# Graph message passing on one core: one gathered tile in sixteen is fetched row by row from SP's queue

## The chip, the cores and the metric

The kernel runs on one core of a Trainium2 chip. The metric is the device time of one execution in microseconds. The kernel before takes 2113.94 us, the median of 3 runs (2111.53 to 2115.44).

## The reference

There are 6250 nodes with 256 features each (64 scalars and 64 vectors of three) and 200000 edges, sorted by their destination. Every edge takes the projected features of its source node, multiplies them by weights that a small network makes from the edge's 16 radial numbers, and by its 4 harmonics, and adds the result to its destination node:

```python
up0 = h0 @ W_up0;  up1 = einsum('ncx,cd->ndx', h1, W_up1)
r = silu(silu(silu(edge_rbf @ M1) @ M2) @ M3);  tpw = (r @ M4).reshape(-1, 4, C)
x0 = up0[snd];  x1 = up1[snd]                      # the gather: 200000 rows of 1 KB
m0e = tpw[:, 0] * x0 * sh0 + tpw[:, 3] * (x1 . sh1) / sqrt(3)
m1e = tpw[:, 1] * x0 * sh1 + tpw[:, 2] * x1 * sh0
msg0, msg1 = segment_sum(m0e, rcv), segment_sum(m1e, rcv)
# then node work: linear layers, a polynomial, norms over the nodes, a residual and a layer norm
```

## The kernel before, in words

A first stage projects all nodes and writes them as rows of 256 floats (1 KB) to a table `up_rows` in DRAM. The edge stage then works on groups of 1024 edges, which are eight tiles of 128: 196 groups, of which 195 are full and the last has three tiles, 1563 tiles in all. Four groups make a round, since there are four slots for the inputs and for the gathered rows (`X0` to `X3`). Each slot is used again once the products of the group that lay in it are done.

For each group g with slot u = g mod 4:
- SP (`near` block of `@block.sync`) waits until the products of group g - 4 are done (`prod_done`), then issues three transfers in `load_edges` (lines 193 to 195): the source indices `idx` (128 x 8 int32), the radial numbers `rbf` and the harmonics `sh`.
- POOL waits for the loads and for the slot, then issues one indirect DMA for each tile (line 474), which gathers 128 rows of `up_rows` by the indices.
- PE and ACT run the small network of the next group, layer by layer (lines 490, 495, 500 and 601), and PE makes the weights `tpw_ps` (line 513).
- DVE waits for all gathers of the group (`gathered`), then makes the products in four banks of two tiles, three instructions for each bank (lines 664 and 668), and also the one-hot matrices `hot` and `shift` (lines 640 to 651).
- PE sums the products of the group before (lines 534 and 537), and DVE adds them to the nodes (line 678); it reads the place from a register load (line 674).
- From round `node_from` on, one tile of node work is done in each round beside the edges (`NodeWork`), with buffers `b0` and, in the tail alone, `b1`.

`run_steps` orders this for every engine: the first two rounds are written out, then a loop over rounds (line 106), a round written out, a second loop with the node work (line 111), and the last round written out. Within a round the four steps are written out. `Path` (line 78) reads one value, the check of whether the fast edge stage fits, and line 85 is the place of the second path's branches. `clear` (line 97) marks on a semaphore of its own that a wait has been passed. The engines' streams are in order; what is issued on SP's queue is started one after the other.

Of the kernel before, what the change touches and what calls it, by code (L numbers as in the profile page):

```python
# [9 lines left out]
I32 = mybir.dt.int32  # L10
BF16 = mybir.dt.bfloat16

P = 128
# [24 lines left out]
class Shapes:  # L38


    def __init__(self, nodes, edges):
        self.nodes = nodes
        self.edges = edges
        self.tiles = -(-(nodes + REACH) // (2 * P))
        self.half = self.tiles * P
        self.rows = 2 * self.half
        self.groups = SLOTS * (-(-edges // (GE * SLOTS)))
        self.edge_tiles = self.groups * TG
        self.padded_edges = self.groups * GE
# [48 lines left out]


def run_steps(engine, step, sz, extra):  # L100


    last = sz.rounds - 1
    for g in range(2 * SLOTS):
        step(g // SLOTS, g % SLOTS, None)
    with engine.Fori(2, sz.node_from) as i:  # L106
        for u in range(SLOTS):
            step(i, u, None)
    for u in range(SLOTS):
        step(sz.node_from, u, 0)  # L110
    with engine.Fori(sz.node_from + 1, last) as i:
        for u in range(SLOTS):
            step(i, u, i - sz.node_from)
    for u in range(SLOTS):
        step(last, u, last - sz.node_from)
    for g in range(sz.groups, sz.groups + extra):
        step(g // SLOTS, g % SLOTS, None)

# [29 lines left out]

def build(nc, x_cm, src_idx, dst_pt, dst_rows, first_dst, sh_in, rbf_in, w_up_dram, table_dram, out, sz):

    G = sz.groups
    with ExitStack() as top:
# [232 lines left out]
        with nc.Block() as block:  # L385
            path = Path(misfit)
            node = NodeWork(nc, top, sz, x, sums, parts)
            edges_near(nc, block, path, sz, up_dram, load_edges, idx, sh, rbf, loaded, parts, lane_row, rel, strip_at,
                       base_i, sums, node)
# [6 lines left out]
def edges_near(nc, block, path, sz, up_dram, load_edges, idx, sh, rbf, loaded, parts, lane_row, rel, strip_at, base_i,  # L396
               sums, node):
# [12 lines left out]
    with ExitStack() as ctx:  # L410
# [37 lines left out]
        shift_done, shifted, added = sem("shift_done"), sem("shifted"), sem("added")  # L448
        gathers_cleared = sem("gathers_cleared")

        n_in = 3

        @block.sync
        def _(sp):
            def step(i, u, k):
                g = SLOTS * i + u
                if isinstance(g, int) and g < SLOTS:
                    return
                at_least(sp, prod_done, BANKS * (g - SLOTS + 1))
                load_edges(sp, g, u)  # L460

            with path.fast(sp):
                run_steps(sp, step, sz, 0)
                sp.wait_ge(added, G)

        @block.gpsimd
        def _(pool):
            def step(i, u, k):
# [12 lines left out]

        @block.tensor
        def _(pe):
# [67 lines left out]

            def step(i, u, k):
                g = SLOTS * i + u
                static = isinstance(g, int)
                ni, nu = slot_of(i, u, 1)
                ahead = not (static and g + 1 >= G)
                here = not (static and g >= G)
                if ahead:
                    layer1(ni, nu)
                if not (static and g < 2):  # L560
                    to_nodes(g - 2, u % 2)
                if here:
                    layer4(g, u, 0)
                if ahead:
# [29 lines left out]
        def _(act):  # L594
# [12 lines left out]

            def step(i, u, k):
                g = SLOTS * i + u
# [24 lines left out]
        def _(dve):  # L634
# [19 lines left out]

            def products(g, i, u, b):
                n = tiles_of(g, b)
                if n == 0:
                    return
                t = slice(first_tile(b), first_tile(b) + n)
# [4 lines left out]
                nc.vector.tensor_tensor(prod[u % 2][:, t, 0::7, :], tpw_ps[b][:, 0:n, 0::3, :],  # L664
                                        X[u][:, t, 0:C].unsqueeze(2).to_broadcast([P, n, 2, C]), ALU.mult)
                x1 = X[u][:, t, C:F].rearrange("p t (k c) -> p t k c", k=3)
# [12 lines left out]

            def step(i, u, k):  # L680
                g = SLOTS * i + u
# [7 lines left out]
                if here:  # L689
                    for b in range(BANKS):  # L690
                        products(g, i, u, b)
                        if k is not None and u in (1, 2):
                            node.contract(dve, k, 0, acc, BANKS * (u - 1) + b)
# [20 lines left out]
def edges_any(nc, block, path, sz, up_dram, sums_dram, dst_pt, dst_rows, load_edges, idx, sh, rbf, loaded, parts,  # L714
# [7 lines left out]
    with ExitStack() as ctx:  # L722
# [61 lines left out]

        n_in = 3

# [400 lines left out]
class NodeWork:  # L1187
# [3 lines left out]
    def __init__(self, nc, ctx, sz, x, sums, parts):  # L1191
# [382 lines left out]
```

## Time and profile before

| what | value |
|---|---|
| median of 3 runs | 2113.94 us |
| the profiled execution's own time | 2110.47 us |
| its span (first to last instruction) | 2108.7 us |
| PE busy, share of the span | 1838.0 us, 87% |
| DVE busy | 1488.7 us, 71% |
| ACT busy | 536.4 us, 25% |
| POOL busy | 1489.8 us, 71% |
| mean of what the DMA engines moved | 116 GB/s |

The span is the time from the first to the last instruction of one profiled execution. Busy time of an engine leaves out register, branch, semaphore and DMA-issuing instructions, so SP has none, though it issues DMAs. In the groups, `SPq` or `DVEq` is the sequencer of that engine, where those instructions run. "issue" is a wait for nothing that the profile shows.

### The profile page before, as it was taken

The numbers are of one execution on the slowest core, as the hardware profiler recorded it, in microseconds if no ns is written. First come the engines' busy times: TensorE is split into PE (matmuls) and PEld (weight loads), VectorE is DVE, ScalarE is ACT, GpSimd is POOL, SyncE is SP. The second block draws the span as 40 slices with busy tenths as digits, with TensorE's granted clock in tenths as the row PEclk, the third lists the DMA queues.
The fourth block names the chain that finished last, engine by engine and source line by source line (L and its number), as shares of the span: only waits on it lengthen the run. The fifth ranks groups of instructions, "written<-read, shape, count | busy, mean of one in ns | idle before, by whom it ended". The sixth has DMA issues, their size and how long they took to land.

```text
span 2108.7 us, 52002 instructions
## 1 busy us (share of the span) xinstructions
PE 1838.0 (87%) x18510; PEld 1016.4 (48%) x18510; DVE 1488.7 (71%) x3639; ACT 536.4 (25%) x1056; POOL 1489.8 (71%) x1572
## 2 busy tenths in 40 slices
PE   5988898888888888888889999999999999999955
PEld 5444444444444444444445555555555555555533
DVE  4567666666666666666667877777777777777748
ACT  2222222222222222222222222222222222222227
POOL 2777777777777777777777777777777777777700
PEclk9899999999999999999999999999999999999975
DMA  8344444444444444444444444444444444444303
GB/s 300 109 115 114 114 113 113 113 115 113 113 114 113 113 114 115 113 113 113 115 114 114 114 114 113 113 115 113 113 113 115 113 114 113 113 113 113 112 15 125
DMA packets 161584, 244.47 MB, mean 116 GB/s; under 512 B 85280, under 2 KB 104864, under 8 KB 161536
## 3 DMA queue, kind: packets, MB, share of 16 engines
q0 software_dynamic: 75024, 204.97, 34.0%
q1 hardware_dynamic: 79904, 32.36, 5.9%
q10 hardware_dynamic: 6608, 6.55, 0.9%
q8 instruction: 24, 0.39, 0.1%
q14 instruction: 24, 0.20, 0.0%
HBM read 230.64 MB, written 13.11 MB: 116 GB/s over the span
## 4 chain that ended last, share of the span: by engine, by line
POOL 67%; issue 24%; DVE 2%; ACT 2%; PE 2%; POOLq 1%; DMA 0%; DVEq 0%; ACTq 0%
POOL near_X L474 67%; ACT fin_y L1416 1%; DVE near_prod L668 1%; DMA near_X<-up_rows,idx 0%; POOLq L92 0%; PE near_tpw_ps L513 0%; DVE fin_z L1464 0%; PE near_hid_ps L500 0%; PE near_hid_ps L490 0%; PE near_hid_ps L495 0%; DVE fin_bn L1474 0%; POOLq L97 0%; POOLq L106 0%; DVE fin_z L1458 0%; ACT fin_squares L1393 0%
## 5 line engine op out<-in xcount | busy, mean ns | idle before, releaser
L474 POOL DMA_INDIRECT near_X<-up_rows,idx x1563 | 1478.1, 946 | 516.6 <-issue 514.2
L668 DVE TENSOR_TENSOR near_prod<-near_tpw_ps,near_X 128x384 f32<-128x384 f32 x1564 | 790.2, 546 | 0.0
L664 DVE TENSOR_TENSOR near_prod<-near_tpw_ps,near_X 128x256 f32<-128x256 f32 x782 | 325.6, 416 | 526.9 <-DMA near_X<-up_rows,idx 515.1
L601 ACT ACTIVATE near_hid<-near_hid_ps 128x512 f32<-128x512 f32 x588 | 351.1, 597 | 1083.4 <-PE near_hid_ps L500 570.0
L513 PE MATMUL near_tpw_ps<-table,near_hid 64*128 64x256 f32 x3136 | 454.5, 408 | 0.0
L534 PE MATMUL near_sum_ps<-near_prod,near_hot 128*24 128x256 f32 x3130 | 250.4, 391 | 196.5 <-DVE sums L678 196.4
L513 PEld LDWEIGHTS near_tpw_ps<-table,near_hid 64*128 64x128 f32 x3136 | 275.6, 189 | 198.5 <-issue 149.9
L537 PE MATMUL near_sum_ps<-near_prod,near_hot 128*24 128x128 f32 x9378 | 338.7, 277 | 0.0
L537 PEld LDWEIGHTS near_sum_ps<-near_prod,near_hot 128*24 128x24 f32 x9378 | 277.9, 104 | 69.2 <-issue 2.3
L534 PEld LDWEIGHTS near_sum_ps<-near_prod,near_hot 128*24 128x24 f32 x3130 | 60.6, 101 | 415.6 <-issue 391.7
L500 PE MATMUL near_hid_ps<-near_hid,table 128*128 128x512 f32 x392 | 236.2, 686 | 1.4 <-ACT near_hid L601 1.4
L490 PE MATMUL near_hid_ps<-rbf,table 32*128 32x512 f32 x392 | 221.5, 645 | 6.9 <-issue 6.2
L495 PE MATMUL near_hid_ps<-near_hid,table 128*128 128x512 f32 x392 | 222.5, 650 | 0.7 <-ACT near_hid L601 0.7
L644 DVE TENSOR_TENSOR near_hot<-near_mark_ps,sh 128x768 f32<-128x768 f32 x196 | 187.7, 957 | 6.8
L548 PEld LDWEIGHTS near_sum_ps<-near_shift,near_strips 128*128 128x128 f32 x784 | 102.2, 190 | 148.2 <-ACT near_strips L606 113.8
L606 ACT ACTIVATE near_strips<-near_sum_ps 128x256 f32<-128x256 f32 x196 | 75.1, 383 | 343.4 <-PE near_sum_ps L537 328.1
L548 PE MATMUL near_sum_ps<-near_shift,near_strips 128*128 128x88 f32 x784 | 132.8, 292 | 1.0 <-ACT near_strips L606 1.0
L495 PEld LDWEIGHTS near_hid_ps<-near_hid,table 128*128 128x128 f32 x392 | 58.7, 189 | 67.2 <-issue 64.6
L678 DVE TENSOR_TENSOR sums<-near_sum_ps,sums 128x176 f32 x196 | 67.0, 342 | 29.4 <-issue 17.5
L500 PEld LDWEIGHTS near_hid_ps<-near_hid,table 128*128 128x128 f32 x392 | 61.5, 198 | 46.7 <-issue 42.2
L490 PEld LDWEIGHTS near_hid_ps<-rbf,table 32*128 32x128 f32 x392 | 57.8, 184 | 54.4 <-issue 51.6
L640 DVE TENSOR_TENSOR near_mark_ps<-near_mark_ps,rel 128x192 f32<-128x192 f32 x196 | 69.6, 355 | 0.0
(128 smaller groups left out, 687.1 us busy)
## 6 DMA issues: line engine op xcount, KB each, us to landing
near_X<-up_rows,idx POOLq DMA_INDIRECT x1563
rbf<-rbf_in_dram SPq DMA_DIRECT2D x196, 64.0 KB
x<-x_cm_dram SPq DMA_DIRECT2D x12, 512.0 KB, 11.1
up_rows<-up_sb ACTq DMA_DIRECT2D x12, 512.0 KB, 5.2
out_dram<-fin_y SPq DMA_DIRECT2D x12, 512.0 KB, 2.9
idx<-src_idx_dram SPq DMA_DIRECT2D x196, 4.0 KB
sh<-sh_in_dram SPq DMA_DIRECT2D x196, 16.0 KB
table<-table_dram SPq DMA_DIRECT2D x1, 998.0 KB, 9.7
```

The source lines that it names most:

```text
L474: pool.indirect_dma_start(out=X[u][:, t, :], out_offset=None, in_=up_dram[:, :], in_offset=bass.IndirectOffsetOnAxis(ap=idx[u][:, t:t + 1] ...
L490: nc.tensor.matmul(hid_ps[:, :], w_m1[rows, :], rbf[u], start=True, stop=True).then_inc(mm1, 1)
L495: nc.tensor.matmul(hid_ps[:, :], w_m2[:, :], hid[:, :], start=True, stop=True).then_inc(mm2, 1)
L500: nc.tensor.matmul(hid_ps[:, :], w_m3[:, :], hid[:, :], start=True, stop=True).then_inc(mm3, 1)
L513: done = nc.tensor.matmul(tpw_ps[2 * r + h][:, k, :, :], hid3[u % 2][rows, q * P:(q + 1) * P], w_m4[rows, h * F:(h + 1) * F], start=True, ...
L534: done = nc.tensor.matmul(strip_ps[rows, :, :], hot[u % 2][:, t, 0, :], prod[u % 2][:, t, 0:4, :], start=k == 0, stop=tiles_of(g, b) == 0)
L537: done = nc.tensor.matmul(strip_ps[rows, 0:c + 1:c, :], hot[u % 2][:, t, c, :], prod[u % 2][:, t, 3 + c:8:4 - c, :], start=False, stop=k = ...
L548: done = nc.tensor.matmul(node_ps[:, b, :], strips[u % 2][:, b * P:(b + 1) * P], shift[u % 2][:, :], start=True, stop=True)
L601: nc.scalar.activation(out[:, :], hid_ps[:, :], ACT.Silu).then_inc((act1, act2, act3)[layer], 1)
L644: nc.vector.tensor_tensor(hot[u % 2][:, :, :, :], marks.unsqueeze(2).to_broadcast([P, TG, 4, NEAR]), sh[u][:, :, :].unsqueeze(3).to_broadc ...
L664: nc.vector.tensor_tensor(prod[u % 2][:, t, 0::7, :], tpw_ps[b][:, 0:n, 0::3, :], X[u][:, t, 0:C].unsqueeze(2).to_broadcast([P, n, 2, C]), ...
L668: done = nc.vector.tensor_tensor(prod[u % 2][:, t, 1 + 3 * v:4 + 3 * v, :], tpw_ps[b][:, 0:n, 1 + v:2 + v, :].to_broadcast([P, n, 3, C]), ...
```

## The change

In every second round one of the 32 tiles of the round, the eighth of slot 3, is no longer gathered by POOL. SP fetches it with 128 plain transfers of one row each, into a ninth place of `X3`. For this SP loads the 128 row numbers of the tile to one partition (`hand_idx`), reads them to registers in seven bundles of 18 or 19, and issues the bundles in the steps around: the one transfer of the row numbers to `hand_idx` in step 2 of the pair of rounds (left out of the diff below), bundles 0 to 4 in steps 3 to 7, bundles 5 and 6 in the first two steps of the next pair. There are 49 rounds, so 24 such tiles. All engines' loops now run over pairs of rounds. The indices and harmonics of a group come in one transfer instead of two, from one array laid out on the host. DVE waits for the rows by two semaphores ahead of the last bank of such a group and reads tiles 6 and 8 there. The second `b` buffer of the node work is laid over `hid`.

```diff
+BUNDLES = 7
+        self.hand_tiles = self.rounds // 2
+def bundle(q):
+    return q * P // BUNDLES, (q + 1) * P // BUNDLES
 def run_steps(engine, step, sz, extra):
-    with engine.Fori(2, sz.node_from) as i:
-        for u in range(SLOTS):
-            step(i, u, None)
+    def looped(begin, end, nodes):
+        with engine.Fori(begin, end) as m:
+            for r in range(2):
+                i = 2 * m + r
+                for u in range(SLOTS):
+                    step(i, u, i - sz.node_from if nodes else None, m, r)
+    unrolled(0)
+    looped(1, first, False)
+    unrolled(first)
+    looped(first + 1, final, True)
+    unrolled(final)
...
-        idx = [keep(f"idx{s}", [P, TG], I32) for s in range(SLOTS)]
-        sh = [keep(f"sh{s}", [P, TG, 4]) for s in range(SLOTS)]
+        edges = [keep(f"edges{s}", [P, 5 * TG]) for s in range(SLOTS)]
+        idx = [edges[s][:, 0:TG].bitcast(I32) for s in range(SLOTS)]
+        sh = [edges[s][:, TG:5 * TG].rearrange("p (t k) -> p t k", t=TG) for s in range(SLOTS)]
...
-            sp.dma_start(idx[u][:, :], src_idx[bass.ds(g * P, P), :]).then_inc(loaded[u], 16)
+            sp.dma_start(edges[u][:, :], edges_in[bass.ds(g * P, P), :]).then_inc(loaded[u], 16)
             sp.dma_start(rbf[u], rbf_in[bass.ds(g * 32, 32), :]).then_inc(loaded[u], 16)
-            sp.dma_start(sh[u][:, :, :].rearrange("p t k -> p (t k)"),
-                         sh_in[bass.ds(g * P, P), :]).then_inc(loaded[u], 16)
...
-        X = [sb(f"X{s}", [P, TG, F]) for s in range(SLOTS)]
+        X = [sb(f"X{s}", [P, TG + (s == SLOTS - 1), F]) for s in range(SLOTS)]
+        hand_idx = sb("hand_idx", [1, P], I32)
+        node.b.append(hid[:, :].rearrange("p (j n) -> p j n", j=J))
+        def in_hand(u, m, r):
+            return r == 1 and u == SLOTS - 1 and not (isinstance(m, int) and m >= sz.hand_tiles)
...
         @block.sync
-            def step(i, u, k):
+            def step(i, u, k, m, r):
                 g = SLOTS * i + u
+                if not (isinstance(g, int) and g < SLOTS):
+                    at_least(sp, prod_done, BANKS * (g - SLOTS + 1))
+                    clear(sp, loads_cleared)
+                    load_edges(sp, g, u)
+                phase = SLOTS * r + u
+                if phase == 2 and not (isinstance(m, int) and m >= sz.hand_tiles):
...
+                if phase >= 3 and not (isinstance(m, int) and m >= sz.hand_tiles):
+                    fetch_rows(m, phase - 3)
+                if phase < 2 and not (isinstance(m, int) and m < 1):
+                    fetch_rows(m - 1, phase + 5)
+            def fetch_rows(n, q):
+                if q == 0:
+                    sp.wait_ge(hand_idx_in, 16 * (n + 1))
+                    clear(sp, fetches_cleared)
+                begin, end = bundle(q)
+                _loads, rows = nc.values_load_multi_w_load_instructions(
+                    hand_idx[0:1, begin:end], engines=(mybir.EngineType.SP,), min_val=0, max_val=sz.rows - 1,
+                    skip_runtime_bounds_check_because="sources are rows of x, as for the gathers")
+                for p, row in zip(range(begin, end), rows):
+                    sp.dma_start(X[SLOTS - 1][p:p + 1, TG, :],
+                                 up_dram[bass.ds(row, 1), :]).then_inc(by_hand[q % 2], 16)
...
         @block.gpsimd
-                for t in range(full(g)):
+                for t in range(full(g) - in_hand(u, m, r)):
...
         DVE, products
-                    dve.wait_ge(gathered[u], 16 * (TG * i + full(g)))
+                    pair = 2 * TG - 1 if u == SLOTS - 1 else 2 * TG
+                    dve.wait_ge(gathered[u], 16 * (pair * m + TG * r + full(g) - in_hand(u, m, r)))
+                if b == BANKS - 1 and in_hand(u, m, r):
+                    from_t = slice(TG - 2, TG + 1, 2)
+                    for s in range(2):
+                        dve.wait_ge(by_hand[s], 16 * hand_rows[s] * (m + 1))
...
-        self.b = [sb(f"b{s}", [P, J, P]) for s in range(2)]
+        self.b = [sb("b0", [P, J, P])]
```

## Rows read from the trace of the kernel before

**Rows 1.** The page, chain that ended last: shares of the span by engine.
```profile
POOL 67%; issue 24%; DVE 2%; ACT 2%; PE 2%; POOLq 1%; DMA 0%; DVEq 0%; ACTq 0%
```
**Rows 2.** The page, groups: line, engine, tiles, count | busy us, mean ns | idle before.
```profile
L474 POOL DMA_INDIRECT near_X<-up_rows,idx x1563 | 1478.1, 946 | 516.6 <-issue 514.2
L664 DVE TENSOR_TENSOR near_prod<-near_tpw_ps,near_X 128x256 f32<-128x256 f32 x782 | 325.6, 416 | 526.9 <-DMA near_X<-up_rows,idx 515.1
```
**Rows 3.** Timeline of POOL, its last three gathers: start us, duration us, what.
```profile
2003.79 0.95 POOL L474 DMA_INDIRECT near_X<-up_rows,idx  x1 [0.30 <-issue]
2005.04 0.95 POOL L474 DMA_INDIRECT near_X<-up_rows,idx  x1 [0.30 <-issue]
2006.29 0.95 POOL L474 DMA_INDIRECT near_X<-up_rows,idx  x1 [0.30 <-issue]
```
**Rows 4.** Timeline of SP in the second loop, two groups' loads, 20 groups apart.
```profile
1500.71 0.33 SPq L193 DMA_DIRECT2D idx<-src_idx_dram  x1
1501.24 0.33 SPq L194 DMA_DIRECT2D rbf<-rbf_in_dram  x1
1501.76 0.33 SPq L195 DMA_DIRECT2D sh<-sh_in_dram  x1
...
1700.73 0.33 SPq L193 DMA_DIRECT2D idx<-src_idx_dram  x1
```
**Rows 5.** Waits of SP: line waited for, us in total, times, longest.
```profile
SPq L193 <- DVE near_prod L668: 1599.7, 192, 22.1
```
**Rows 6.** Lines 193 and 195, instructions: duration ns min/median/max, first and last start.
```profile
L193 SPq FUSED_REGOPS  x180: 46/65/71, 110.3 to 1940.6; - x180
...
L195 SPq DMA_DIRECT2D sh<-sh_in_dram x196: 332/333/442, 29.2 to 1981.4; - x196
L195 SPq FUSED_REGOPS  x180: 42/43/47, 111.4 to 1941.6; - x180
L195 SPq MOVE sh<-sh_in_dram x180: 29/29/29, 111.5 to 1941.7; - x180
```
**Rows 7.** Timeline of SP, the last group's loads, written out with constant addresses.
```profile
1980.58 0.33 SPq L193 DMA_DIRECT2D idx<-src_idx_dram  x1
1980.95 0.45 SPq L194 DMA_DIRECT2D rbf<-rbf_in_dram  x1
1981.44 0.43 SPq L195 DMA_DIRECT2D sh<-sh_in_dram  x1
```
**Rows 8.** Line 97, the marks after a wait, on POOL.
```profile
L97 POOLq EVENT_SEMAPHORE  x196: 17/17/43, 52.4 to 1988.5; - x196
```
**Rows 9.** Line 106, the first loop's own instructions on SP.
```profile
L106 SPq FUSED_REGOPS  x24: 59/59/65, 101.5 to 1022.3; - x24
...
L106 SPq ALU_OP  x24: 41/41/45, 142.4 to 1062.0; - x24
L106 SPq COMPARE_BRANCH  x24: 40/45/58, 142.5 to 1062.1; - x24
```
**Rows 10.** Lines 78 and 674, loads of one value into a register.
```profile
L78 SPq TENSOR_LOAD <-misfit x1: 462/462/462, 51.5 to 51.5; - x1
...
L674 DVEq FUSED_REGOPS  x241: 46/190/190, 81.9 to 2021.2; - x121
L674 DVEq TENSOR_LOAD <-base_i x196: 300/306/324, 81.5 to 2020.9; - x196
```
**Rows 11.** The DMA view: queues (packets, MB, share of 16 engines), and one issue's landing.
```profile
q1 hardware_dynamic: 79904, 32.36, 5.9%
...
q8 instruction: 24, 0.39, 0.1%
...
w_up<-w_up_dram SPq DMA_DIRECT2D x1, 128.0 KB, 2.1
```
**Rows 12.** Line 85, the branches past the second path: durations ns, first and last start.
```profile
L85 ACTq COMPARE_BRANCH  x2: 45/48/50, 2039.4 to 2042.0; - x2
L85 DVEq COMPARE_BRANCH  x2: 56/59/62, 2040.0 to 2043.0; - x2
```

More of the change, by code:

```diff
@@ L97, in clear, with unrolled @@
     engine.sem_inc(passed, 1)
+def bundle(q):
+    return q * P // BUNDLES, (q + 1) * P // BUNDLES
 def run_steps(engine, step, sz, extra):
-    last = sz.rounds - 1
-    for g in range(2 * SLOTS):
-        step(g // SLOTS, g % SLOTS, None)
-    with engine.Fori(2, sz.node_from) as i:
-        for u in range(SLOTS):
-            step(i, u, None)
[L109 to L115, printed above, removed]
+    first, final = sz.node_from // 2, (sz.rounds - 1) // 2
+    def unrolled(m):
+        for i in range(2 * m, min(2 * m + 2, sz.rounds)):
+            for u in range(SLOTS):
+                step(i, u, i - sz.node_from if i >= sz.node_from else None, m, i % 2)
+    def looped(begin, end, nodes):
+        with engine.Fori(begin, end) as m:
+            for r in range(2):
+                i = 2 * m + r
+                for u in range(SLOTS):
+                    step(i, u, i - sz.node_from if nodes else None, m, r)
[4 more added lines that the diff above has]
+    unrolled(final)
     for g in range(sz.groups, sz.groups + extra):
-        step(g // SLOTS, g % SLOTS, None)
+        i = g // SLOTS
+        step(i, g % SLOTS, None, i // 2, i % 2)
 def run_groups(engine, step, groups, extra):
@@ L146, in slot_of, with build @@
     return i + (u + ahead) // SLOTS, (u + ahead) % SLOTS
-def build(nc, x_cm, src_idx, dst_pt, dst_rows, first_dst, sh_in, rbf_in, w_up_dram, table_dram, out, sz):
+def build(nc, x_cm, edges_in, hand_in, dst_pt, dst_rows, first_dst, rbf_in, w_up_dram, table_dram, out, sz):
     G = sz.groups
@@ L387, in build @@
             node = NodeWork(nc, top, sz, x, sums, parts)
-            edges_near(nc, block, path, sz, up_dram, load_edges, idx, sh, rbf, loaded, parts, lane_row, rel, strip_at,
+            edges_near(nc, block, path, sz, up_dram, hand_in, load_edges, idx, sh, rbf, loaded, parts, lane_row, rel, strip_at,
                        base_i, sums, node)
@@ L393, in build, with edges_near @@
             finish(nc, block, sz, x, sums, out, identity, fold_halves, parts, eps_col, node)
-def edges_near(nc, block, path, sz, up_dram, load_edges, idx, sh, rbf, loaded, parts, lane_row, rel, strip_at, base_i,
+def edges_near(nc, block, path, sz, up_dram, hand_in, load_edges, idx, sh, rbf, loaded, parts, lane_row, rel, strip_at, base_i,
                sums, node):
@@ L448, in edges_near @@
         shift_done, shifted, added = sem("shift_done"), sem("shifted"), sem("added")
-        gathers_cleared = sem("gathers_cleared")
-        n_in = 3
+        gathers_cleared, loads_cleared, fetches_cleared = (
+            sem(f"{name}_cleared") for name in ("gathers", "loads", "fetches"))
+        hand_idx_in, by_hand = sem("hand_idx_in"), [sem(f"by_hand{s}") for s in range(2)]
+        n_in = 2
+        hand_rows = [sum(bundle(q)[1] - bundle(q)[0] for q in range(s, BUNDLES, 2)) for s in range(2)]
@@ L453, in _ @@
+        def in_hand(u, m, r):
+            return r == 1 and u == SLOTS - 1 and not (isinstance(m, int) and m >= sz.hand_tiles)
         @block.sync
         def _(sp):
-            def step(i, u, k):
+            def step(i, u, k, m, r):
                 g = SLOTS * i + u
[L457 to L460, printed above, removed]
+                if not (isinstance(g, int) and g < SLOTS):
[4 more added lines that the diff above has]
+                if phase == 2 and not (isinstance(m, int) and m >= sz.hand_tiles):
+                    sp.dma_start(hand_idx[:, :], hand_in[bass.ds(m, 1), :]).then_inc(hand_idx_in, 16)
+                if phase >= 3 and not (isinstance(m, int) and m >= sz.hand_tiles):
[13 more added lines that the diff above has]
+                                 up_dram[bass.ds(row, 1), :]).then_inc(by_hand[q % 2], 16)
@@ L467, in _, with step @@
         def _(pool):
-            def step(i, u, k):
+            def step(i, u, k, m, r):
                 g = SLOTS * i + u
@@ L550, in to_nodes, with step @@
                 done.then_inc(shifted, 1)
-            def step(i, u, k):
+            def step(i, u, k, m, r):
                 g = SLOTS * i + u
@@ L606, in copy_strips, with step @@
                 nc.scalar.activation(strips[u % 2][:, :], sum_ps[:, 0:F], ACT.Copy).then_inc(strips_out, 1)
-            def step(i, u, k):
+            def step(i, u, k, m, r):
                 g = SLOTS * i + u
@@ L653, in make_shift, with products @@
                                         ALU.is_equal).then_inc(shift_done, 1)
-            def products(g, i, u, b):
+            def products(g, i, u, m, r, b):
                 n = tiles_of(g, b)
@@ L658, in products @@
                     return
-                t = slice(first_tile(b), first_tile(b) + n)
+                t = from_t = slice(first_tile(b), first_tile(b) + n)
                 if b == 0:
-                    dve.wait_ge(gathered[u], 16 * (TG * i + full(g)))
+                    pair = 2 * TG - 1 if u == SLOTS - 1 else 2 * TG
+                    dve.wait_ge(gathered[u], 16 * (pair * m + TG * r + full(g) - in_hand(u, m, r)))
                     at_least(dve, summed, g - 1)
+                if b == BANKS - 1 and in_hand(u, m, r):
+                    from_t = slice(TG - 2, TG + 1, 2)
+                    for s in range(2):
+                        dve.wait_ge(by_hand[s], 16 * hand_rows[s] * (m + 1))
                 dve.wait_ge(mm4, BANKS * g + b + 1)
                 nc.vector.tensor_tensor(prod[u % 2][:, t, 0::7, :], tpw_ps[b][:, 0:n, 0::3, :],
-                                        X[u][:, t, 0:C].unsqueeze(2).to_broadcast([P, n, 2, C]), ALU.mult)
-                x1 = X[u][:, t, C:F].rearrange("p t (k c) -> p t k c", k=3)
+                                        X[u][:, from_t, 0:C].unsqueeze(2).to_broadcast([P, n, 2, C]), ALU.mult)
+                x1 = X[u][:, from_t, C:F].rearrange("p t (k c) -> p t k c", k=3)
                 for v in range(2):
@@ L678, in add_nodes, with step @@
                 nc.vector.tensor_tensor(here, node_ps, here, ALU.add).then_inc(added, 1)
-            def step(i, u, k):
+            def step(i, u, k, m, r):
                 g = SLOTS * i + u
@@ L690, in step @@
                     for b in range(BANKS):
-                        products(g, i, u, b)
+                        products(g, i, u, m, r, b)
                         if k is not None and u in (1, 2):
@@ L783, in edges_any @@
         rank_step = sem("rank_step")
-        n_in = 3
+        n_in = 2
         @block.sync
@@ L1555 @@
         "x_cm": x_cm,
-        "src_idx": src_p.transpose(0, 2, 1).reshape(sz.groups * P, TG),
+        "edges_in": np.concatenate([
+            np.ascontiguousarray(src_p.transpose(0, 2, 1), np.int32).view(np.float32).reshape(sz.groups * P, TG),
+            sh_p.transpose(0, 2, 1, 3).reshape(sz.groups * P, TG * 4)], axis=1),
+        "hand_in": src_p[2 * SLOTS - 1::2 * SLOTS, TG - 1, :],
         "dst_pt": dst_p.transpose(2, 0, 1).reshape(P, sz.edge_tiles),
@@ L1559 @@
         "first_dst": dst_p[:, 0::TG // BANKS, 0].T.reshape(1, BANKS * sz.groups),
-        "sh_in": sh_p.transpose(0, 2, 1, 3).reshape(sz.groups * P, TG * 4),
         "rbf_in": rbf_p.transpose(0, 1, 3, 2).reshape(sz.groups * 32, 4 * P),
@@ L1569 @@
     out = nc.dram_tensor("out_dram", (sz.rows, F), F32, kind="ExternalOutput").ap()
-    build(nc, aps["x_cm"], aps["src_idx"], aps["dst_pt"], aps["dst_rows"], aps["first_dst"], aps["sh_in"],
+    build(nc, aps["x_cm"], aps["edges_in"], aps["hand_in"], aps["dst_pt"], aps["dst_rows"], aps["first_dst"],
           aps["rbf_in"], aps["w_up"], aps["table"], out, sz)
```

## The prediction

> **What bounds the kernel now.** I read the chain of waits first. 67% of it is the gathers of POOL and 24% is "issue", time in which an engine waited for nothing recorded [rows 1]. The groups of part 5 say the same: 1563 gathers keep POOL busy for 1478.1 us, with about 514 us of issue gaps between them, and DVE's first product of a group waits for gathered data 515.1 us in all, in 193 of 196 groups [rows 2]. POOL's timeline shows the pitch: a gather starts every 1.25 us [rows 3], so a group of eight takes 10.0 us and two rounds (eight groups) 80.0 us. SP's stream agrees: from the load at 1500.71 to the one at 1700.73 lie 20 groups, 10.0 us each [rows 4]. SP itself waits 1599.7 us for DVE [rows 5]; it is nearly idle, and this is the time the change spends.
>
> **What goes.** In 24 of the 24.5 pairs of rounds POOL issues 63 gathers in place of 64, so a pair takes 63 x 1.25 = 78.8 us if nothing else is late: 24 x 1.25 = 30 us less. DVE can follow: its mean wait for gathers before a group is 515.1 / 193 = 2.7 us [rows 2], more than 1.25. The third transfer of every group goes too, which saves SP's time alone.
>
> **What SP must now do in a pair.** It holds for every DMA that SP issues: the transfer runs elsewhere, but the instruction stream of SP is serial. Inside a loop an address is made by a register operation and a move, and then comes the DMA: 43 + 29 + 333 ns plus gaps, and the three starts stand 0.53 and 0.52 us apart [rows 4, 6]. Where the address is a constant the starts are 0.37 and 0.49 us apart [rows 7], so the DMA alone seldom comes oftener than each 0.47 us. The form of the transfer does not show in the 0.33 us: idx (32 bytes for each of 128 partitions), rbf (2 KB for each of 32) and sh (128 bytes for each of 128) take the same. A row transfer needs its row number times 1024 bytes, so it has the same three instructions. Bounds: 0.37 us (best static pitch) and 0.53 us; a train of single rows is nearest to the looped rows, I take 0.523.
> - Rows: 128 x 0.523 = 66.9 us.
> - Loads: eight groups with two transfers and one of the row numbers: 17 x 0.525 = 8.9 us (before: 24 x 0.525 = 12.6).
> - The threshold of the wait for DVE: its operation takes 65 ns and an extra one stands ahead of it, some 0.11 us a group [rows 6]: 0.9 us. Nine new marks of the kind that POOL has for 17 ns and a gap: 0.5 us [rows 8]. The back jump: 41 + 45 + 59 ns and gaps, 0.3 us [rows 9].
> - Seven loads of 18 or 19 row numbers into registers. The trace has loads of one value: 462 ns on SP, once, and 306 ns on DVE in the steady state, where the next operation then waits until 190 ns are over [rows 10]. One instruction for a bundle at the DVE price is 0.50 us, seven are 3.5 us. Were it one instruction for each number, 128 x 0.306 = 39 us would be added. I take 3.5, since the call hands over one slice, and keep the other end as a rival.
> - Code. SP's loop grows from some 45 instructions to about 450 (3 x 128 for the rows alone). The whole run fetched code in 24 packets, 0.39 MB [rows 11], so no loop of before fetches its body anew. A jump to code that is not there costs 2.6 us on ACT and 2.9 us on DVE, the distance of the two branches of one line [rows 12]. Whether SP's longer body stays resident no row shows: 0 or about 2.6 us per pair. I take 2.6, as the body becomes ten times as long.
>
> Sum: 66.9 + 8.9 + 0.9 + 0.5 + 0.3 + 3.5 = 81.0 us, and 83.6 with the jump. Both are above 78.8: SP becomes the engine that sets the pace.
>
> The Trainium skill, page "Advanced Engine Details and Errata", section "ISA Cache", gives the engines other than TensorE 32 KB for code in two lines of 256 instructions. By that rule about 450 instructions fit only if they begin close to a line's start, so the term of 2.6 us would mostly be paid; the 24 packets of the trace agree for the short loops, and nothing here shows it for a long one.
>
> **From SP's pace to the time.** SP queues in order, so behind a bundle of 18 rows stands the load of the next group, and POOL's gathers, PE's first layer and DVE's hot matrix of that group wait for it. The load has a lead: the last group's is issued at 1980.58 and its three gathers begin at 2003.79 [rows 3, 7], 23 us later; less some 2.1 us for landing, as a small transfer shows [rows 11], about 20 us may be lost before POOL stands. The hand-fetched rows have less lead: the last bundle is issued after the load of the group two behind the one that needs it, so it has landed some 1.0 + 18 x 0.52 + 2.1 = 12.5 us after that load's wait opened, and DVE wants it some 18 us after (two groups of 10.0 less the last product). That is a lag of DVE which it makes up at its own pace when POOL is ahead, so I let the 20 us stand. With T for SP's pair, the change is -30 + 24 x (T - 78.8) - 20, if the middle term is above 20. For T = 83.6: -30 + 115 - 20 = +65 us. The profiled execution took 2110.5 us (span 2108.7 and 1.8 around it), so 2175.5; it lies 3.5 us under the median of 2113.9, so I forecast 2179 us.
>
> **Hidden or nothing.** The larger row transfers' traffic: the queue of SP has 79904 packets for 5.9% of the DMA engines' time [rows 11]. If each row is cut in sixteen, 24 x 128 x 16 = 49152 packets are added and 25088 go with the merged load, at the same mean price some 2% of the engines' time, beside 34% for the gathers; below, one packet for a row, it is less than before. I take 0; without that cover a gather would land later, and DVE's 2.7 us pay first. The strided operand of DVE's last product (two tiles that do not lie side by side) keeps its shape: 0, at most the 0.1 us or so by which equal forms differ, in 24 groups. The single buffer b of the node work is backed by a buffer of the edge stage and is used only in the tail again: 0. Loops twice as long on PE, DVE, ACT and POOL: at worst the same jump of 2.6 to 2.9 us per pair on each, beside a wait of 2.7 us in each group; on POOL, whose body stays near 90 instructions, I count none.
>
> **The rivals.**
> - SP keeps up (faster). It needs T under 78.8 + 20 / 24 = 79.6, which is a row under about 0.51 us without the jump or 0.49 with it. For it: the static pitch of 0.47, and a row only 2% cheaper (6% with the jump) would do. Against: all dynamic starts in the loop are 0.52 to 0.53 apart. The time is 2110.5 - 30 + 3.5 = 2084 us. The Trainium skill speaks for this rival: page "DMA: Bandwidth & Descriptors", section "Issuing engines are not separate DMA queues", holds the sequencer's time to start a DMA to be "usually small relative to the DMA itself"; by that rule SP's 128 issues would not count. The trace differs for small transfers: an issue holds SP for 0.33 us [rows 6], while a packet of its queue takes 25 ns on average, 5.9% of 16 x 2108.7 us over 79904 [rows 11].
> - The terms cancel (same). T = 80.9 is the break-even, and T between 80.7 and 81.1 gives 2110 to 2118 us; it is the sum without the jump, 81.0.
> - SP is bound harder: the load of a bundle takes 1.0 us in place of 0.5, and a row 0.54. T = 69.1 + 8.9 + 1.7 + 7.0 + 2.6 = 89.3 would be +202; with only one of both about 87, +147, that is 2260.
> - One register load for each number: T = 81 + 35 = 116, 24 x 37 - 50 = +845, near 2960 us.
>
> **Chances.** SP sets the pace and the kernel is slower: 0.61 (0.45 for the forecast and its neighbours of T 81.5 to 86, 0.13 for more, 0.03 for one load each). SP keeps up wholly or nearly: 0.32. Within 0.2%, which is about what a measurement of this kernel tells from no change: 0.07. The likeliest case's own range is 2129 to 2237 (T of 81.5 and 86). The two signs together need 2081 to 2270: 0.32 + 0.07 + 0.45 and a part of the rest.
>
> **What would show it.** SP's timeline: starts of row transfers 0.52 apart, no long wait for DVE left at the load's line. POOL: idle time ahead of the first gather of a group, put down to the load. If SP keeps up, POOL's gathers still stand 1.25 apart without a hole and SP waits for DVE some us in each pair. The register load's own rows show 0.3 us or more; the packets of code show more than 24 if the loop does not stay resident. The forecast is wrong if a row costs under 0.49 us, or if SP's wait for DVE stays over 100 us.

## The result: 15% slower

The changed kernel takes 2434.02 us (median of 4 runs, 2430.17 to 2434.46), the kernel before 2114.09 us on the same chip. The ratio is 1.151, with a 95% interval of 1.1495 to 1.1524. The forecast was 2179 us, with a range of 2081 to 2270: the direction was right, the size was not, 65 us against 320.

The changed kernel's page has its chain of waits on SP's sequencer, where before it had POOL's gathers [rows 1]. Line 507 is the row transfer, line 503 the load of a bundle's row numbers into registers:

```profile
SPq 59%; issue 23%; PE 7%; DVE 5%; DMA 1%; ACT 1%; DVEq 1%; ACTq 0%
SPq L507 32%; SPq L503 21%; SPq L211 3%; SPq L212 3%; DVE near_prod L721 2%; PE near_hid_ps L548 2%; PE near_tpw_ps L561 2%; DMA near_X<-up_rows 1%; PE near_sum_ps L585 1%; PE near_sum_ps L582 1%; ACT fin_y L1469 1%; DVEq L727 0%; DVE sums L731 0%; PE near_hid_ps L543 0%; PE near_hid_ps L538 0%
...
L522 POOL DMA_INDIRECT near_X<-up_rows,edges x1539 | 1454.8, 945 | 851.6 <-issue 477.4
```

A gather costs what it did (945 ns), 24 are gone, but POOL now sits idle 851.6 us before them, against 516.6 [rows 2]. The waits of the changed kernel say for whom, and what SP itself has left (waiter, releaser, us in total, times, longest):

```profile
POOL near_X L522 <- DMA rbf<-rbf_in_dram: 281.3, 82, 8.2
DVE near_prod L717 <- DMA near_X<-up_rows: 329.3, 24, 16.2
SPq L100 <- DVE near_prod L721: 72.6, 42, 11.4
```

POOL waits for the loads that SP issues late, and DVE waits for the hand-fetched rows once for each of the 24 tiles, up to 16.2 us. SP's wait for DVE has shrunk from 1599.7 us [rows 5] to 72.6. In the first loop SP is full. In the second it is not wholly: the same wait, first over 11 pairs of rounds of the first loop (153.9 to 1178 us), then over 8 of the second (1448.6 to 2214.1 us), and beside the second one of DVE's waits for the rows of SP:

```profile
SPq L100 <- DVE near_prod L721: 10.1, 16, 0.8
...
SPq L100 <- DVE near_prod L721: 39.1, 16, 4.4
...
2020.37 0.42 DVE L717 TENSOR_TENSOR near_prod<-near_tpw_ps,near_X 128x256 f32<-128x256 f32 x1 [15.89 <-DMA near_X<-up_rows]
```

SP waits 0.9 us a pair in the first loop and 4.9 us in the second. I read this as a circle: DVE waits for the last rows of SP, and then SP for the slot that DVE's products free.

TensorE (PE) ran at a lower mean granted clock, 0.873 of full speed against 0.961, and its busy time is 1911.8 us against 1838.0. It has 7% of the chain; in the kernels below that lose the slowdown without changing any matmul the clock is back at 0.96.

SP's timeline shows where its time goes (start us, length of the group of issues in us, instruction, count):

```profile
1091.84 2.29 SPq L507 DMA_DIRECT2D near_X<-up_rows  x6
1094.50 0.36 SPq L211 DMA_DIRECT2D edges<-edges_in_dram  x1
1095.05 0.32 SPq L212 DMA_DIRECT2D rbf<-rbf_in_dram  x1
1099.45 7.65 SPq L507 DMA_DIRECT2D near_X<-up_rows  x18
1107.46 0.36 SPq L211 DMA_DIRECT2D edges<-edges_in_dram  x1
1108.02 0.33 SPq L212 DMA_DIRECT2D rbf<-rbf_in_dram  x1
```

The 18 rows take 7.65 us; most starts lie 0.41 to 0.42 us apart. Between the load of rbf and the first row lie 4.1 us in which no DMA is issued. The instructions of lines 503 and 507 fill that hole (durations in ns, min/median/max, first and last start; the first two rows are line 503 in short windows, two bundles of 18 numbers each, one after the other):

```profile
L503 SPq TENSOR_LOAD <-near_hand_idx x1: 3857/3857/3857, 1095.4 to 1095.4; - x1
L503 SPq TENSOR_LOAD <-near_hand_idx x1: 1602/1602/1602, 1108.4 to 1108.4; - x1
...
L503 SPq TENSOR_LOAD <-near_hand_idx x168: 1562/3867/4085, 53.6 to 2289.8; - x168
L507 SPq FUSED_REGOPS  x3072: 37/37/48, 55.2 to 2301.7; - x192
L507 SPq MOVE near_X<-up_rows x3072: 29/29/38, 55.3 to 2301.8; - x192
L507 SPq DMA_DIRECT2D near_X<-up_rows x3072: 218/228/284, 55.4 to 2301.8; - x192
```

It is one instruction for a bundle, as I took, but it takes 1.56 to 1.61 us in bundles 0 and 2 and 3.84 to 4.09 us in the five others, the same in every pair of rounds. In all it is 549.6 us, 22.9 us a pair. A pair lasts 93.7 us on average, counted between the bundles 0 of pairs 1 and 23 (153.9 and 2214.1 us).

The third part is code. The queues of instruction fetches went from 24 and 24 packets to 33 and 208:

```profile
q14 instruction: 208, 1.70, 0.2%
q8 instruction: 33, 0.54, 0.1%
```

### The profile page after: what moved, and what is told of

Its sections match the earlier page's. It is cut to its first block, busy times and chain, and to the rows that moved or that the text cites. A ratio compares the mean times of both kernels' runs of the same rounds, so it can differ in the third digit from the quotient of the medians.

```text
span 2432.5 us, 60817 instructions
## 1 busy us (share of the span) xinstructions
PE 1911.8 (79%) x18510; PEld 1044.4 (43%) x18510; DVE 1498.2 (62%) x3639; ACT 537.8 (22%) x1056; POOL 1466.5 (60%) x1548
## 3 DMA queue, kind: packets, MB, share of 16 engines
q1 hardware_dynamic: 57872, 35.52, 5.3%
## 4 chain that ended last, share of the span: by engine, by line
SPq 59%; issue 23%; PE 7%; DVE 5%; DMA 1%; ACT 1%; DVEq 1%; ACTq 0%
SPq L507 32%; SPq L503 21%; SPq L211 3%; SPq L212 3%; DVE near_prod L721 2%; PE near_hid_ps L548 2%; PE near_tpw_ps L561 2%; DMA near_X<-up_rows 1%; PE near_sum_ps L585 1%; PE near_sum_ps L582 1%; ACT fin_y L1469 1%; DVEq L727 0%; DVE sums L731 0%; PE near_hid_ps L543 0%; PE near_hid_ps L538 0%
## 5 line engine op out<-in xcount | busy, mean ns | idle before, releaser
L522 POOL DMA_INDIRECT near_X<-up_rows,edges x1539 | 1454.8, 945 | 851.6 <-issue 477.4
L582 PE MATMUL near_sum_ps<-near_prod,near_hot 128*24 128x256 f32 x3130 | 260.7, 406 | 317.0 <-DVE sums L731 317.0
L561 PE MATMUL near_tpw_ps<-table,near_hid 64*128 64x256 f32 x3136 | 468.1, 419 | 0.0
L561 PEld LDWEIGHTS near_tpw_ps<-table,near_hid 64*128 64x128 f32 x3136 | 282.8, 195 | 203.8 <-issue 87.1
L585 PE MATMUL near_sum_ps<-near_prod,near_hot 128*24 128x128 f32 x9378 | 347.5, 282 | 0.0
L538 PE MATMUL near_hid_ps<-rbf,table 32*128 32x512 f32 x392 | 235.1, 681 | 135.1 <-DMA rbf<-rbf_in_dram 127.8
L548 PE MATMUL near_hid_ps<-near_hid,table 128*128 128x512 f32 x392 | 241.1, 699 | 1.4 <-ACT near_hid L649 1.4
L543 PE MATMUL near_hid_ps<-near_hid,table 128*128 128x512 f32 x392 | 239.2, 694 | 0.7 <-ACT near_hid L649 0.7
L692 DVE TENSOR_TENSOR near_hot<-near_mark_ps,edges 128x768 f32<-128x768 f32 x196 | 187.7, 958 | 6.8
L731 DVE TENSOR_TENSOR sums<-near_sum_ps,sums 128x176 f32 x196 | 66.9, 341 | 181.1 <-PE near_sum_ps L596 127.8
L596 PE MATMUL near_sum_ps<-near_shift,near_strips 128*128 128x88 f32 x784 | 139.5, 303 | 1.0 <-ACT near_strips L654 1.0
L543 PEld LDWEIGHTS near_hid_ps<-near_hid,table 128*128 128x128 f32 x392 | 62.7, 201 | 72.7 <-issue 70.4
L548 PEld LDWEIGHTS near_hid_ps<-near_hid,table 128*128 128x128 f32 x392 | 63.8, 205 | 49.0 <-issue 44.5
```

What stands on the lines that cost most here:

```text
L522: pool.indirect_dma_start(out=X[u][:, t, :], out_offset=None, in_=up_dram[:, :], in_offset=bass.IndirectOffsetOnAxis(ap=idx[u][:, t:t + 1] ...
L538: nc.tensor.matmul(hid_ps[:, :], w_m1[rows, :], rbf[u], start=True, stop=True).then_inc(mm1, 1)
L543: nc.tensor.matmul(hid_ps[:, :], w_m2[:, :], hid[:, :], start=True, stop=True).then_inc(mm2, 1)
L548: nc.tensor.matmul(hid_ps[:, :], w_m3[:, :], hid[:, :], start=True, stop=True).then_inc(mm3, 1)
L561: done = nc.tensor.matmul(tpw_ps[2 * r + h][:, k, :, :], hid3[u % 2][rows, q * P:(q + 1) * P], w_m4[rows, h * F:(h + 1) * F], start=True, ...
L582: done = nc.tensor.matmul(strip_ps[rows, :, :], hot[u % 2][:, t, 0, :], prod[u % 2][:, t, 0:4, :], start=k == 0, stop=tiles_of(g, b) == 0)
```

## The experiments

Each ratio is to the kernel before, run again on the same chip: its median was 2115.4 us beside the first four kernels and 2111.5 us beside the last five. Differences between kernels are taken from these.

**Aligned bundles.** The numbers are 4 bytes each, and only bundles 0 and 2 of the changed kernel begin on a multiple of 16 bytes. This edit of the changed kernel moves all seven there.

```diff
 def bundle(q):
-    return q * P // BUNDLES, (q + 1) * P // BUNDLES
+    return 4 * (q * 32 // BUNDLES), 4 * ((q + 1) * 32 // BUNDLES)
```

> The only edit: the seven bundles begin on multiples of four row numbers (0, 16, 36, 52, 72, 88, 108), so on 16 bytes, and not at 0, 18, 36, 54, 73, 91, 109. In the changed kernel the number loads take 1.56 to 1.61 us in bundles 0 and 2 and 3.84 to 4.09 us in the five others, in every pair of rounds. Theory A, the start decides: bundles 0 and 2 start on 16 bytes (0 and 144), the others don't. Then all seven loads take 1.4 to 1.8 us, some 11.2 us a pair in place of 22.9, SP's pair shrinks from 93.7 to about 82.0 us, and the time is 2110.5 - 30 + 24 x (82.0 - 78.8) = about 2157 us. Theory B, the moment decides (what else is under way in the steps of bundles 1 and 3 to 6): the loads stay at 3.8 us or more there and the time stays at 2434 us. Theory C, the code fetches set SP's pair: the loads shrink and the time falls by less than half of the 270 us.

Measured: 2125.9 us, ratio to before 1.0041 (1.0026 to 1.0055). Line 503 of the aligned kernel:

```profile
L503 SPq TENSOR_LOAD <-near_hand_idx x168: 1136/1386/1420, 54.6 to 1985.7; - x168
```

Theory A on the loads holds: all are short, 9.0 us a pair. Of the 320 us, 309 are gone with this one edit. The time fell by 31 us more than I expected; the loads, 1.14 to 1.42 us, came out shorter than the 1.4 to 1.8 us of theory A. The pairs of the first loop take 78.9 us on average, POOL's own 63 x 1.25, those of the second loop, but for its first, 83.0 to 85.0. SP's own work is 77 us in either loop, below POOL's pace. What is left in the second loop shows as SP's wait for DVE, the circle again, here from 1300 to 1900 us, some seven pairs:

```profile
SPq L100 <- DVE near_prod L721: 49.4, 14, 6.8
```

**The rest of the change alone, with a probe.** No rows by SP; the probe is 25 loads at the end of SP's work in the edge stage.

```diff
         def in_hand(u, m, r):
-            return r == 1 and u == SLOTS - 1 and not (isinstance(m, int) and m >= sz.hand_tiles)
+            return False
...
+                for n, (begin, count) in enumerate(PROBES):
+                    _loads, rows = nc.values_load_multi_w_load_instructions(
+...
```

> The rest of the change alone: loops over pairs of rounds, indices and harmonics in one transfer, the second buffer b over hid; no row is fetched by SP and POOL gathers all eight tiles. After the last group's loads, where SP waits for the end of the edge stage, 25 number loads of 1 to 20 values from different starts are issued, each followed by one row transfer. Theory A: the pace is POOL's, 2106 to 2118 us, and the probe's loads split by their start: on 16 bytes some 85 ns a value, else some 210 ns a value. Theory B: the probe's loads depend on the count alone. A rival on the time: longer loops cost a code fetch in every pair also without the rows (2.5 us x 24 = 60 us on an engine that has no slack, so up to 2170 us).

Measured: 2116.4 us against 2115.4, ratio 1.0004 (0.9994 to 1.0014). Longer loops, the merged load and the shared buffer cost nothing that can be measured while SP has time. Seven of the probe's loads, in this order: 4 numbers from place 0, 4 from 1, 16 from 0, 16 from 2, 18 from 0, 18 from 2, 20 from 0:

```profile
L509 SPq TENSOR_LOAD <-near_hand_idx x1: 542/542/542, 1990.5 to 1990.5; - x1
L509 SPq TENSOR_LOAD <-near_hand_idx x1: 1116/1116/1116, 1991.5 to 1991.5; - x1
L509 SPq TENSOR_LOAD <-near_hand_idx x1: 1201/1201/1201, 2003.3 to 2003.3; - x1
L509 SPq TENSOR_LOAD <-near_hand_idx x1: 3501/3501/3501, 2005.0 to 2005.0; - x1
L509 SPq TENSOR_LOAD <-near_hand_idx x1: 1636/1636/1636, 2015.9 to 2015.9; - x1
L509 SPq TENSOR_LOAD <-near_hand_idx x1: 3938/3938/3938, 2018.0 to 2018.0; - x1
L509 SPq TENSOR_LOAD <-near_hand_idx x1: 1430/1430/1430, 2028.8 to 2028.8; - x1
```

From a start on 16 bytes, four numbers more cost (1201 - 542) / 3 = 220 ns, and those left over after the last four cost as much each (18 numbers take 1636, but 20 take 1430). From another start each number costs (3501 - 1116) / 12 = 199 ns. My expectation of 85 ns for each number read the first case wrongly: the price is by fours. This one run excludes both rivals on the load, the moment at which it is issued and the count alone: SP was idle otherwise, and equal counts differ by up to 2.3 us.

**Rows without number loads.** The changed kernel, but SP's 128 rows of a tile are 128 neighbouring rows, from the row on whose number is the loop's count, and not the edges' sources. It leaves out the true sources of these tiles, so its sums are not those of the reference.

```diff
-                _loads, rows = nc.values_load_multi_w_load_instructions(
...
-                for p, row in zip(range(begin, end), rows):
+                for p in range(begin, end):
                     sp.dma_start(X[SLOTS - 1][p:p + 1, TG, :],
-                                 up_dram[bass.ds(row, 1), :]).then_inc(by_hand[q % 2], 16)
+                                 up_dram[bass.ds(n + p, 1), :]).then_inc(by_hand[q % 2], 16)
```

> The row transfers stay, 128 in a pair with an address from a register, but the address is the loop's count plus a constant, so no number load is issued and the rows fetched are not the sources. If the number loads are what puts SP over POOL's pace, its pair falls from 93.7 by 22.9 to about 71 us, below 78.8, and the whole gain shows: 2084 us, gathers 1.25 us apart without holes. If instead the row transfers disturb the gathers, or the code fetches hold SP, the time stays above 2110 us. If the pitch of a row were 0.52 us as predicted, SP's pair would be 128 x 0.52 + 17 x 0.525 + 5 = 80.5 us, and the time about 2120 us; the changed kernel's rows at 0.41 us speak against it.

Measured: 2086.9 us, ratio 0.9866 (0.9849 to 0.9882). The row transfers alone fit into the pair, and they don't disturb the gathers: POOL's row of this kernel has the same duration and almost no wait beyond the gaps.

```profile
L519 POOL DMA_INDIRECT near_X<-up_rows,edges x1539 | 1455.1, 945 | 509.0 <-issue 501.7
```

So without the number loads nothing of the slowdown is left and the whole gain is there, with all else on SP in place. That is not a share of a sum: SP costs time only beyond POOL's 78.8 us a pair, so what one term costs depends on the others, as the written-out kernels below show. The rows fetched are neighbours in DRAM; that scattered ones disturb the gathers no more is shown by the written-out kernel with aligned bundles below, which has the same gain.

**One tile in three rounds, aligned.** ROUNDS is 3, and so is the number of rounds in the body of both loops; one line of the edit:

```diff
-        self.hand_tiles = self.rounds // 2
+        self.hand_tiles = self.rounds // ROUNDS
```

> Aligned bundles, and SP fetches one tile in every third round instead of every second (16 tiles in place of 24, loops over three rounds). SP's triple is 128 x 0.41 + 11.2 + 12 x 1.15 + some 5 of code fetches = 82.6 us against POOL's 12 x 10.0 - 1.25 = 118.75 us. Theory A: it fits with room, and the time falls by 16 x 1.25 = 20 us to about 2094 us. The rival, that rows by SP cost the gathers or DVE something beside SP's own time, or that the longer loops on DVE (some 450 instructions) and SP cost more than the fetches give: 2110 us or more.

Measured: 2095.4 us, ratio 0.9909 (0.9892 to 0.9925), as theory A has it. It beats both kernels.

**SP's stream written out; then DVE's too.** Both start from the aligned kernel.

```diff
+    if straight:
+        for m in range(final + 1):
+            unrolled(m)
+    else:
...
-                run_steps(sp, step, sz, 0)
+                run_steps(sp, step, sz, 0, True)
```

> The aligned kernel with one more edit: SP's stream is written out for all 49 rounds, without a loop. In the aligned kernel a pair of rounds takes 78.9 us in the first loop, which is POOL's 63 gathers, but 83 to 85 us in the second loop, where the node work runs; SP has a hole of 2.6 us behind its back jump in each pair and DVE one of 3.1 us. Theory A, the code fetch behind SP's jump makes the second loop late: the hole goes, and the pairs of the second loop fall to about 81 us, the time by 9 x 3 = 25 us to about 2100 us. Theory B, the jump of DVE or the order of SP's queue (a bundle can't be started before the wait for the next slot is passed) makes it: no change beyond 5 us, 2121 to 2130 us.

> As the kernel with SP's stream written out, and DVE's too. If the two jumps together are what holds the second loop, its pairs fall to 78.8 us and the whole gain of 24 gathers is left: about 2087 us, as without number loads. If it is the order of SP's queue, the second loop stays above 81 us and the time above 2100 us.

Measured: 2083.2 us with SP's alone, ratio 0.9868 (0.9852 to 0.9885), and 2082.6 with both, 0.9860 (0.9844 to 0.9877). It is SP's loop that made the second loop late: almost all its pairs take 78 to 80 us now. The gain is 39 us and not 25, and the code fetch of theory A is not the whole of it. SP's own work in a pair fell from 77 to 71 us, and 2.7 us of this are register operations for the addresses of the loads and the thresholds of the waits, which written-out code has as constants. This run does not tell what each of the two parts is worth. DVE's jump adds nothing. These two are the fastest kernels tried, with the full 24 gathers gained.

**The changed kernel with both streams written out.**

> The changed kernel with its unaligned bundles, SP's and DVE's streams written out. It sizes the code term in SP's pair, where SP has no slack: the holes counted in one pair are 2.5 to 2.9 us behind the jump, 1.3 us once and some 1.1 us in parts, 5 us in all, so the pair should fall from 93.7 to about 89 us (less than that if straight code also has to wait for its fetch) and the time from 2434 by 24 x 5 = 120 us to about 2315 us. If the code term is only the 2.6 us of my prediction: 2370 us. If SP is not the bound but DVE's wait for the last rows in a circle with SP's wait for the slot: less than 40 us.

Measured: 2283.7 us, ratio 1.0809 (1.0791 to 1.0827). The pairs take 86.3 to 88.2 us. So the loops cost (319.9 - 172.1) / 24 = 6.2 us a pair, and by the starts of the pairs 93.7 - 87.0 = 6.6 (from 93.65 and 87.04), more than the 5 that I expected. Not all of this is code. From the last row of a bundle to the next number load the looped kernel takes 1.3 us, the written-out one 1.0, as here:

```profile
1043.00 0.37 SPq L215 DMA_DIRECT2D edges<-edges_in_dram  x1
1043.42 0.42 SPq L216 DMA_DIRECT2D rbf<-rbf_in_dram  x1
```

The two issues stand 0.42 us apart and not 0.55, since the address is a constant. In eight groups that is 2.6 us of the 6.6. Holes in which SP issues nothing and waits for nothing make 4.2 us a pair in the looped kernel and 1.1 in the written-out one, 3 us; the remaining 1 us is less waiting for DVE. In the changed kernel's timeline one sees two of the holes at the start of an iteration, 3.1 us before the first load and 1.9 us from one load's start to the next, where 0.55 is usual:

```profile
1050.79 0.23 SPq L507 DMA_DIRECT2D near_X<-up_rows  x1
1054.09 0.37 SPq L211 DMA_DIRECT2D edges<-edges_in_dram  x1
1055.95 0.34 SPq L212 DMA_DIRECT2D rbf<-rbf_in_dram  x1
```

The Trainium skill, page "Advanced Engine Details and Errata", section "ISA Cache", gives two lines of 256 instructions; the trace agrees with it so far as the short loops of before fetched nothing (no packet of either queue from 180 to 1108 us), and the long one fetches in each iteration.

**One tile in three rounds with the unaligned bundles, and with nine smaller ones.** The second differs from the first in one number.

```diff
-BUNDLES = 7
+BUNDLES = 9
```

> One tile in every third round as before, but with the bundles as in the changed kernel (0, 18, 36, ...), so with the dear number loads. SP's triple is 52.6 + 22.9 + 13.8 + 5 = 94 us against POOL's 118.75 us. If only the sum on SP against POOL's pace counts, it is as fast as the aligned one, 2094 to 2098 us. If a dear number load also holds up the loads that POOL, PE and DVE wait for, or the rows come late for DVE, it is slower than the aligned one by more than 4 us.

> One tile in every third round with unaligned bundles, as in the run that took 2130 us, but nine bundles of 14 or 15 rows in place of seven of 18 or 19. The number loads together stay the same (six dear ones of about 3.1 us, three of about 1.4 us: 22.8 us for a tile against 22.9), and so do the rows. What changes is one step: 1.2 + 3.1 + 5.9 = 10.2 us in place of 1.2 + 3.9 + 7.6 = 12.7 us, against POOL's 10.0 us for a group. Theory A, SP falls behind by the excess of each step and the loads of the later groups come late, though SP has time left at the end of the three rounds: the lag of 7 x 2.7 = 19 us shrinks to some 2 us and the time falls to 2095 to 2102 us. Theory B, the sum of the dear loads, or something that a dear load holds up elsewhere, costs the 35 us: no change, 2125 to 2135 us.

Measured: 2130.4 us with seven (ratio 1.0081, 1.0059 to 1.0103), 2092.0 us with nine (0.9911, 0.9895 to 0.9928). With seven bundles SP had time left, and the kernel was still slower than before: the first theory, that only the sum on SP counts, fell. The waits of the two kernels, first with seven and then with nine:

```profile
POOL near_X L521 <- DMA rbf<-rbf_in_dram: 48.2, 50, 3.6
...
SPq L101 <- DVE near_prod L720: 421.0, 63, 12.5
```

```profile
POOL near_X L521 <- issue: 500.0, 1507, 41.0
POOL near_X L521 <- DVE near_prod L720: 9.1, 30, 0.3
...
SPq L101 <- DVE near_prod L720: 376.8, 76, 13.2
```

With seven, SP waits 421 us for DVE and POOL waits 48 us for SP, both in one kernel: SP's spare time lies in the steps without rows, where it can't work ahead, since the next load waits for its slot. A step with 18 rows and a dear load takes some 12.7 us against POOL's 10.0, and seven in a row spend the lead. With steps of 10.2 us the wait for the load is gone, at the same sum. The steps as SP's timeline shows them (kernel with seven bundles, then with nine):

```profile
1076.48 7.70 SPq L506 DMA_DIRECT2D near_X<-up_rows  x19
...
1089.21 7.63 SPq L506 DMA_DIRECT2D near_X<-up_rows  x18
```

```profile
1034.38 5.67 SPq L506 DMA_DIRECT2D near_X<-up_rows  x14
...
1045.91 5.65 SPq L506 DMA_DIRECT2D near_X<-up_rows  x14
...
1054.30 6.05 SPq L506 DMA_DIRECT2D near_X<-up_rows  x15
```

Starts of neighbouring bundles lie 12.73 us apart in the first. In the second they lie 11.5 and 8.4 apart, a step with a dear load, 1.3 us of it a wait for DVE, and one with a cheap one. The number loads take 366.6 us in all with seven bundles and 366.4 with nine, so theory B falls. How much of the 38 us is SP's lag itself stays open: TensorE's granted clock was 0.927 with seven and 0.951 with nine, and its busy time 1903.1 and 1859.3 us; no run separates what its slower stretches add.

## Why the prediction was right in its direction and wrong in its size

- **POOL as the bound, 1.25 us for a gather, 30 us to be gained.** Right. The kernel without number loads gains 28.4 us (2115.4 to 2086.9), the aligned one with SP's stream written out 28.3.
- **SP becomes the bound.** Right: its chain, its shrunken wait, POOL's wait for the load. In the second loop DVE and SP bind each other in part, which the prediction did not have.
- **Rows: 66.9 us, measured 53.** A quarter too high. 128 x 0.415 = 53.1. I took all three instructions from the looped loads; the register operation and the move cost the same (37 and 29 ns), but the DMA itself holds SP for 228 ns, not 333. I had argued that the form does not matter, from three forms that all have many partitions [rows 6]. The 0.47 us that I took for a constant address is not the mean of its two pitches 0.37 and 0.49 either, which is 0.43; only the rival used it. The rival "SP keeps up" had its condition here, a row under 0.49 us, met; what defeated it was another term.
- **Loads of eight groups, thresholds and marks: 10.6 us** (8.9 + 0.9 + 0.5 + 0.3). Measured 10.6, holes and waits left out.
- **Number loads: 3.5 us, measured 22.9.** This is the step that failed. "One instruction for a bundle at the DVE price" used a load of one value for a load of 18 [rows 10], and the other end, one instruction for each number (39 us), was a rival with 0.03. The truth lay between, nearer to that end: one instruction whose price goes by the numbers. In the rival "bound harder" I had allowed 1.0 us for a bundle; it was 3.3 on average. For one value the price was right (464 ns in the probe). The Trainium skill, page "DMA: Bandwidth & Descriptors", section "Latency and other measured facts", gives a floor of some 600 ns for such a load; by that the seven would be at least 4.2 us, an estimate. The measured loads of 18 and 19 numbers lie above the floor, 1.56 to 4.09 us, and the load of one number below it, 464 ns.
- **Code: 2.6 us, measured 4.2.** The mechanism was right, the term too small: one far jump was priced, and there are several holes per iteration, 2.5 us behind the jump, 1.3 us once and some of 0.35 us. Written-out code keeps 1.1 us of such holes. The 6.6 us between the two kernels are more than this term, as shown above.
- **The sum.** 83.6 predicted, 93.7 measured, the mean of pairs 1 to 22: -14 on the rows, +20 on the number loads (23.1 us with the gaps behind them), +1.6 on the code and +2.7 of waits, most of them for DVE, which the sum did not have. The two large errors have opposite signs, and so T was only 10 us off.
- **From T to the time.** With T = 93.7 my formula gives -30 + 24 x 14.9 - 20 = +308; measured +320. Without the lead of 20 us it is +328. So some 8 us of the lead was there at most. But this T has the 2.7 us of waiting in it; from SP's own 91.0 us the formula gives -30 + 24 x 12.2 - 20 = +243. That it comes near with 93.7 is no merit of the step: the missing 77 us are the circle with DVE and the lead. The prediction saw the shorter lead of the last bundle (5.5 us) and set it aside; DVE's 24 waits of up to 16.2 us for rows show that it was spent, in each pair, and in the second loop it came back as SP's own wait. It is an argument from the numbers; no run took only that wait away.
- **Side effects at 0.** Right: 2116.4 us without rows by SP. That a row might be cut in sixteen pieces was wrong, it is one packet: SP's queue has 57872 packets in all, within 40 of 79904 (before) - 25088 (the merged load) + 3072 (the rows) + 24 (their numbers).
- **Chances.** 0.61 on slower was on the right side; the part above 2270 had too little, since the rival "bound harder" let the number loads double, and they grew to six and a half times their term.

The steps in a row, which the formula with a sum over the pair does not have, are of their own size: with seven bundles in three rounds the same sum cost 38 us more than with nine (2130.4 and 2092.0).

## What to carry to other kernels

Price a sequencer's instruction at the count that it will have, not at the count that the trace happens to show, and where the trace has only the count one, let the range reach to count times price. When an engine's idle queue is to take work, compare each step with the pace of the bound engine, not only the sum, since work behind an in-order wait can't be done ahead. Begin register loads on 16 bytes in groups of four, and look at the length of a loop's body before rows of work are written into it.

## What the runs showed of the hardware

- A register load by SP from SBUF takes 464 ns for one number; from a start on 16 bytes 542 ns for 4, 1201 for 16 and 1430 for 20; from other starts 1116 for 4, 3501 for 16 and 3938 for 18.
- A transfer of one row of 1 KB holds SP for 228 ns, one over 32 or 128 partitions for 329 to 364 ns in the loops (medians); with its address from a register a row comes each 0.41 to 0.42 us.
- 3072 such rows beside the gathers left a gather at 945 ns and did not delay them.
- SP's loop of some 450 instructions fetched code in each iteration and had 4.2 us of holes in it, 1.1 us when written out; with the operations for addresses and thresholds and with less waiting the written-out pair is 6.6 us shorter. DVE's stream was written out with it; beside aligned bundles that made no difference (2083.2 and 2082.6 us). The loops of one round fetched no code.
